# A layer of linear attention and a routed expert FFN: logits from wider projections, the first shared tile at the end of stage A, router steps between low parts

### What does this kernel compute?

```python
# attention: 16 heads of 16; q a softmax over its head's 16 columns (times 16 ** -0.5), k = exp(k);
# each bucket of 64 tokens reads the sum of all earlier buckets of its sequence
qkv = x @ W_qkv.T
den = einsum('bhnsd,bhnd->bhns', q, cumsum_of_k_before)
attn = einsum('bhnsd,bhnde,bhns->bhnse', q, cumsum_of_kv_before, 1 / maximum(den, 1e-6))
x = layernorm(x + attn @ W_out.T)
# FFN: one shared expert, and the best 2 of 8 for every token
logits = x @ router_w.T + router_b
routing = softmax(logits)
sel_w, sel_idx = top_k(routing, 2)
sel_w = sel_w / sel_w.sum()
y = ffn_shared(x) + sum_k sel_w[k] * ffn[sel_idx[k]](x)   # ffn: gelu(x @ w1.T + b1) @ w2.T + b2, 256 -> 1024 -> 256
x = layernorm(x + y)
```

### Which lines change?

- The router's weights, with the mean over the inputs taken out, stand as eight more columns in the weights of q (x times them) and, multiplied by the output weights, in the output projection. The eight columns of their sum, times the reciprocal deviation, plus the bias, are the logits; the transposes of the normalised rows, their copy and the logits products go. The pipeline is one step shorter.
- ScalarE does the first four chunks of shared tile 0 ahead of the last layer norm of stage A, with GELU's table loaded before; TensorE no longer waits for the logits before tile 0.
- The router's steps stand between the low parts of tiles 0 and 1; the softmax is replaced by a power on GpSimd, and the rank matmuls move into tile 1 and banks of their own.
- The expert numbers of the half tiles are loaded in TensorE's registers during the first two routed tiles and ahead of the last one.

```diff
+RW = D + EXPERTS
...
 EPS = 1e-5
-A_LAG = 5
...
-        PRE, TOT = bank[4], bank[5]
+        RB_PS = X2B[:, (2 + KC) * EXPERTS:(3 + KC) * EXPERTS]
+        MEAN_PS, R0_PS, RW_PS = X2B[:, 0:EXPERTS], X2B[:, EXPERTS:2 * EXPERTS], X2B[:, 2 * EXPERTS:(2 + KC) * EXPERTS]
+        PRE, TOT = bank[6][:, 0:n_te], bank[7][:, 0:n_te]
...
-                if live(t, 4):
-                    wait(pe, s_x2, t - 3)
-                    wait(pe, s_lgo, t - 4)
-                    for g in range(KC):
-                        mm = pe.transpose(X2B[:, g * P:(g + 1) * P], x2[k % 2][:, g * P:(g + 1) * P], ident)
-                    mm.then_inc(s_x2T, 1)
+            def router_weights():
+                pe.wait_ge(s_rw, 16)
+                for c in range(KC):
+                    mm = pe.matmul(MEAN_PS, const[:, C_ONE:C_ONE + P], rw[:, c, :], start=(c == 0), stop=(c == KC - 1))
+                mm.then_inc(s_mean, 1)
+            def router_out():
+                pe.wait_ge(s_wrows, 16)
+                for k in range(KC):
+                    for c in range(KC):
+                        mm = pe.matmul(RW_PS[:, k * EXPERTS:(k + 1) * EXPERTS], wout_rows[:, c, k * P:(k + 1) * P],
+                                       rwc[:, c, :], start=(c == 0), stop=(c == KC - 1))
+                mm.then_inc(s_rwp, 1)
             def step(t, k):
...
-                    mm.then_inc(s_lg, 1)
                 if live(t, 0):
                     wait(pe, s_xl, t + 1)
                     wait(pe, s_qsub, t)
-                    project(Q[:, 0:D], k, 0, D).then_inc(s_q, 1)
+                    if not (isinstance(t, int) and t < 2):
+                        wait(pe, s_rx, t)
+                    q_end = D if isinstance(t, int) and t == 0 else RW
+                    project(Q[:, 0:q_end], k, 0, q_end).then_inc(s_q, 1)
                     wait(pe, s_vc, t)
                     if isinstance(t, int) and t == 0:
                         pe.wait_ge(s_init, 2)
-                    project(KV[:, :], k, D, 3 * D).then_inc(s_kv, 1)
-                    turn_x2(t, k)
+                    project(KV[:, :], k, RW, RW + 2 * D).then_inc(s_kv, 1)
+                    if isinstance(t, int) and t == 0:
+                        pe.wait_ge(s_rwc, 1)
+                        project(R0_PS, k, D, RW).then_inc(s_r0, 1)
                 if live(t, 1):
...
-                        pe.wait_ge(s_w0, 48)
+                        pe.wait_ge(s_w0, 32)
+                        pe.wait_ge(s_rwo, 1)
                     wait(pe, s_aTe, t - 1)
                     wait(pe, s_res, t - 2)
                     for g in range(KC):
-                        mm = pe.matmul(WO[:, 0:D], attnT[k % 2][:, g * P:(g + 1) * P], wout[:, g, :],
+                        mm = pe.matmul(WO[:, 0:RW], attnT[k % 2][:, g * P:(g + 1) * P], wout[:, g, :],
                                        start=(g == 0), stop=(g == KC - 1))
                     mm.then_inc(s_wo, 1)
-                if not live(t, 0):
-                    turn_x2(t, k)
+                if isinstance(t, int) and t == 1:
+                    router_out()
             pe.wait_ge(s_const, 16)
+            router_weights()
...
-                    if ranks and f == FC // 2:
+                    if ranks and f == 0:
                         pe.wait_ge(s_hot, 1)
-                        pe.matmul(PRE[:, 0:n_te], const[:, C_TRI:C_TRI + P], r_tmp[0], start=True, stop=True)
-                        pe.matmul(TOT[:, 0:n_te], const[:, C_ONE:C_ONE + P], r_tmp[0], start=True, stop=True)\
+                        pe.matmul(PRE, const[:, C_TRI:C_TRI + P], hot, start=True, stop=True)
+                        pe.matmul(TOT, const[:, C_ONE:C_ONE + P], hot, start=True, stop=True)\
                             .then_inc(s_rank, 1)
                 wait(pe, s_yo, 2 * i)
-                if ranks:
-                    pe.wait_ge(s_ranked, 1)
...
                                            stop=(f == FC - 1 and src is hl))
-                    along(f)
+                    if along is not None:
+                        along(f)
+                    elif isinstance(n, int) and n < 2 and f % 2 == 0:
+                        single_base[FULL + 4 * n + f // 2] = expert_base(FULL + 4 * n + f // 2)
...
-                last, base = expert_base(FULL - 1), expert_base(FULL)
+                last = expert_base(FULL - 1)
+                single_base[SLOT_TILES - 1] = expert_base(SLOT_TILES - 1)
                 tile(HEAD + FULL - 1, (HEAD + FULL - 1) % 2, FULL - 1, base=last,
-                     along=lambda f: single_hidden(FULL, base, f))
-                following = expert_base(FULL + 1)
+                     along=lambda f: single_hidden(FULL, single_base[FULL], f))
                 for n in range(FULL, SLOT_TILES):
-                    ahead = None
                     for f in range(FC):
-                        single_out(n, base, f)
+                        single_out(n, single_base[n], f)
                         if n + 1 < SLOT_TILES:
-                            single_hidden(n + 1, following, f)
-                        if f == FC // 2 and n + 2 < SLOT_TILES:
-                            ahead = expert_base(n + 2)
-                    base, following = following, ahead
+                            single_hidden(n + 1, single_base[n + 1], f)
             def first(tile):
-                pe.wait_ge(s_lgo, TILES)
                 pe.wait_ge(s_wl, W_CHUNKS)
-                tile(0, 0, None, ranks=True)
-                tile(1, 1, None)
+                tile(0, 0, None)
+                tile(1, 1, None, ranks=True)
                 tile(2, 0, None)
...
+                if isinstance(t, int) and t == TILES + 2:
+                    act.wait_ge(s_res, TILES)
+                    act.wait_ge(s_wl, W_CHUNKS)
+                    tile(0, 0, None, 0, FC // 2)
                 if live(t, 1):
...
+                if isinstance(t, int) and t == TILES:
+                    act.activation(warm[:], const[:, C_NEG:C_NEG + 1], ACT.Gelu_apprx_tanh)
...
-                act.wait_ge(s_lgo, TILES)
-                act.wait_ge(s_wl, W_CHUNKS)
-                tile(0, 0, None)
+                tile(0, 0, None, FC // 2, FC)
                 tile(1, 1, None)
                 tile(2, 0, None)
...
+                    if not (isinstance(t, int) and t == 0):
+                        dve.tensor_copy(xr[k % 4][:, D:RW], Q[:, D:RW]).then_inc(s_rx, 1)
                     wait(dve, s_qmax, t + 1)
...
-                if live(t, 5):
-                    wait(dve, s_lg, t - 4)
-                    row = logits[:, t - 5, :] if isinstance(t, int) else \
-                        logits[:, bass.ds(t - 5, 1), :].rearrange("p a e -> p (a e)")
-                    dve.tensor_tensor(row, X2B[:, D:D + EXPERTS], const[:, C_RB:C_RB + EXPERTS], ALU.add)\
-                        .then_inc(s_lgo, 1)
                 if live(t, 3):
...
                     dve.tensor_scalar(shift[o], mv[o][:, 0:1], rstd[o], -1.0, ALU.mult, ALU.mult).then_inc(s_shift, 1)
+                    row = logits[:, t - 3, :] if isinstance(t, int) else \
+                        logits[:, bass.ds(t - 3, 1), :].rearrange("p a e -> p (a e)")
+                    dve.scalar_tensor_tensor(row, s[o][:, D:RW], rstd[o], RB_PS,
+                                             ALU.mult, ALU.add).then_inc(s_lgo, 1)
                 if live(t, 1):
...
+                    wait(dve, s_lgo, t - 3)
+                    dve.tensor_tensor(s[k % 2], WO[:, 0:RW], xr[(k - 2) % 4], ALU.add).then_inc(s_res, 1)
                     wait(dve, s_res, t - 1)
-                    dve.bn_stats(stats, s[k % 2]).then_inc(s_st, 1)
+                    dve.bn_stats(stats, s[k % 2][:, 0:D]).then_inc(s_st, 1)
                     wait(dve, s_rstd, t - 3)
                     wait(dve, s_st, t - 1, alone=True)
                     dve.bn_aggr(mv[k % 2], stats).then_inc(s_mv, 1)
+                if isinstance(t, int) and t == 0:
+                    dve.wait_ge(s_r0, 1)
+                    dve.tensor_copy(xr[0][:, D:RW], R0_PS).then_inc(s_rx, 1)
+                if isinstance(t, int) and t == 1:
+                    dve.wait_ge(s_rwp, 1)
+                    dve.tensor_copy(wout[:, :, D:RW], RW_PS.rearrange("p (c e) -> p c e", c=KC)).then_inc(s_rwo, 1)
...
                 .then_inc(s_init, 1)
+            dve.wait_ge(s_mean, 1)
+            dve.tensor_copy(RB_PS, const[:, C_RB:C_RB + EXPERTS])
+            dve.scalar_tensor_tensor(rwc, MEAN_PS.unsqueeze(1).to_broadcast([P, KC, EXPERTS]), -1.0 / D, rw[:],
+                                     ALU.mult, ALU.add).then_inc(s_r, 1)
+            dve.wait_ge(s_r, 2)
+            dve.tensor_copy(wqkv[0][:, :, D:RW], rwc).then_inc(s_r, 1)
+            dve.wait_ge(s_r, 3)
+            dve.tensor_tensor(wqkv[1][:, :, D:RW], rwc, wqkv[0][:, :, D:RW], ALU.subtract).then_inc(s_rwc, 1)
             dve.wait_ge(s_const, 16)
...
             rev = const[:, C_REV:C_REV + EXPERTS].unsqueeze(1).to_broadcast([P, TILES, EXPERTS])
```

(128 more changed lines are left out.)

52 lines of the change are left out of this document (26 added, 26 removed).

### What does the profiler show before the change?

The page is one execution under the profiler, slowest core; times in us unless marked ns, Lnnn a source line. Parts: engine busy times, 40 slices in busy tenths (PEclk is TensorE's granted clock), DMA queues, the critical chain, the costliest instruction groups (busy, mean ns, idle before and its releaser), DMA issues.

```text
span 789.5 us, 22426 instructions
## 1 busy us (share of the span) xinstructions
PE 754.0 (96%) x6508; PEld 625.3 (79%) x6509; DVE 372.1 (47%) x1025; ACT 465.4 (59%) x1045; POOL 398.4 (50%) x457
## 2 busy tenths in 40 slices
PE   4999999999799999999999999999999999999985
PEld 2777777777578888888888888888888888778875
DVE  3667666666574333334343333334333333333574
ACT  4787887877435555555555555555555545655664
POOL 2788888887238787023343433343333333223364
PEclk9999999999699999999999999999999999999998
DMA  7777777786349998334444334444333334333843
GB/s 228 222 260 239 258 228 249 236 256 199 121 120 281 251 276 227 75 49 67 67 67 59 55 59 60 67 67 67 59 57 60 59 59 68 46 52 62 234 124 117
DMA packets 135037, 106.71 MB, mean 135 GB/s; under 512 B 71376, under 2 KB 124368, under 8 KB 134992
## 3 DMA queue, kind: packets, MB, share of 16 engines
q1 hardware_dynamic: 121696, 88.37, 41.3%
q0 software_dynamic: 13296, 17.77, 13.7%
HBM read 49.73 MB, written 42.87 MB: 117 GB/s over the span
## 4 chain that ended last, share of the span: by engine, by line
PE 85%; DVE 7%; issue 3%; POOL 2%; ACT 2%; DMA 1%; SPq 0%; DVEq 0%; POOLq 0%; ACTq 0%
PE bank L650 28%; PE bank L669 27%; PE bank L559 8%; PE bank L550 5%; PE bank L697 4%; PE bank L683 3%; PE bank L619 3%; PE bank L609 3%; DVE region L1083 2%; PE bank L590 1%; DVE region L1127 1%; PE bank L570 1%; ACT region L803 1%; PE bank L579 1%; DMA const<-in_const 1%
## 5 line engine op out<-in xcount | busy, mean ns | idle before, releaser
L816 ACT ACTIVATE region<-bank,b 128x256 f32<-128x256 f32 (+1 forms) x448 | 202.8, 453 | 251.3 <-PE bank L650 186.8
L669 PE MATMUL bank<-weights,region 128*128 (+1 forms) x2256 | 257.6, 273 | 4.4 <-DVE region L1083 4.3
L650 PE MATMUL bank<-region,weights 128*128 128x256 bf16 x2256 | 259.2, 276 | 1.5 <-issue 0.4
L1083 DVE TENSOR_TENSOR region<-region 128x512 bf16<-128x512 f32 (+1 forms) x224 | 146.1, 652 | 230.3 <-ACT region L803 230.3
L650 PEld LDWEIGHTS bank<-region,weights 128*128 (+1 forms) x2256 | 219.7, 99 | 35.5 <-issue 5.1
L669 PEld LDWEIGHTS bank<-weights,region 128*128 128x128 bf16 x2256 | 218.0, 98 | 35.0 <-DVE region L1083 7.2
L1265 POOL DMA_INDIRECT residual_rows<-region,row_slot x71 | 113.9, 1604 | 145.1 <-DVE region L1115 128.7
L803 ACT ACTIVATE region<-region 128x512 bf16<-128x512 f32 (+1 forms) x224 | 131.7, 588 | 5.5 <-PE bank L669 3.7
L1250 POOL TENSOR_SCALAR row_slot<-mark,const 128x1 int32<-128x1 f32 x71 | 24.5, 350 | 125.5 <-DMA residual_rows<-region,row_slot 83.7
L559 PE MATMUL bank<-region 128*128 128x512 bf16 (+1 forms) x384 | 70.3, 335 | 8.3 <-DMA const<-in_const 8.3
L1196 POOL TENSOR_TENSOR weights<-region,weights 128x1152 f32 (+1 forms) x32 | 75.9, 2373 | 0.0
(11 more groups left out here) (127 smaller groups left out, 656.2 us busy)
## 6 DMA issues: line engine op xcount, KB each, us to landing
region<-in_ffn SPq DMA_DIRECT2D x32, 576.0 KB, 4.1
slot_rows_split<-zero SPq DMA_DIRECT2D x31, 286.5 KB, 3.9
region<-token_rows_split SPq DMA_DIRECT2D x16, 512.0 KB, 7.1
region<-residual_rows SPq DMA_DIRECT2D x27, 256.0 KB, 5.7
region<-in_b SPq DMA_DIRECT2D x40, 128.0 KB, 3.2
region<-in_xT SPq DMA_DIRECT2D x16, 256.0 KB, 4.2
region<-in_x SPq DMA_DIRECT2D x32, 128.0 KB, 4.0
token_rows_split<-region SPq DMA_DIRECT2D x32, 128.0 KB, 3.7
```

Source lines behind the costliest of these rows:

```text
L650: mm = pe.matmul(H[f % 4][:, 0:TILE], weights(part * ALL_W + c * FF + f * P, P), XT[p][:, xpart * KC + c, :], start=(m == 0 and c == 0), s ...
L669: mm = pe.matmul(Y[h][:, 0:D], src[:, f, h * P:(h + 1) * P], w2, start=(f == 0 and part == 0 and src is hh), stop=(f == FC - 1 and src is hl))
L816: act.activation(hf[f // 2 % 2][:, f % 2, columns(n)], H[f % 4][:, 0:width], ACT.Gelu_apprx_tanh, bias=bias).then_inc(s_g, 1)
L1083: dve.tensor_tensor(hl[:, 2 * g:2 * g + 2, columns(n)], hf[g % 2][:, :, columns(n)], hh[:, 2 * g:2 * g + 2, columns(n)], ALU.subtract).the ...
```

### How long did it take before?

| | before |
|---|---|
| time, median of 3 | 791.03 us (788.95 to 791.35) |
| the profiled execution | 791.41 us, its span 789.5 us |
| TensorE busy, whole span | 754.0 us, 96% |
| 40 to 200 us: TensorE, GpSimd, ScalarE, VectorE busy | 157.99, 132.24, 125.78, 107.49 of 160 us |
| 200 to 210 us: TensorE busy, granted clock | 7.50 of 10 us, 0.56 |
| 210 to 220 us | 8.13 of 10 us, 0.76 |
| 250 to 300 us | 50.0 of 50 us, 1.00 |
| chain that ended last | PE 85%, DVE 7%, issue 3% |

### Faster or slower?

Faster: a run takes 2.5% less time than it did.

| | before | after |
|---|---|---|
| time, median | 790.95 us (788.95 to 791.35) | 770.07 us (769.73 to 773.47) |
| ratio | | 0.9753, 95% interval 0.9738 to 0.9768 |
| the profiled execution's span | 789.5 us | 768.4 us |
| third tile's q product starts | 20.98 us | 20.07 us |
| last output projection ends | 198.47 us | 189.29 us |

The table is read downwards by its differences: stage A ends 9.2 us earlier, the way from there to tile 3 is 8.6 us shorter (48.15 us before, 39.55 after), tiles 3 to 10 take the same, the routed tiles and half tiles are 3.3 us shorter, and the end is unchanged. That is the whole 21.1 us of the spans. Of the 9.2 us, 0.9 us are there by the third tile's q product; the part on the start says why they aren't the change's.

A forecast was written before the change was run, and what follows sets the result against it. The prediction took TensorE to bound stage A at 5.6 us a tile. Its terms, 791 - 15 (stage A) - 9 (seam) - 1 (half tiles) + 1.5 (start), gave 767.5; it predicted 768 us, range 758 to 779.

The forecast's parts named there:

- the seam: From stage A's last output projection to shared tile 3: 9 of the 17 us lost there expected back.
- the half tiles: In the half tiles, expert numbers are only loaded elsewhere: about 1 us gained.
- stage A: TensorE bounds its tiles; removed transposes and logits products bring 5.6 us a tile to 5.1: 0.5 x 30 tiles = 15 us.
- The start: At the kernel's start, two more loads, a product and five VectorE steps to wait for: 1.5 us lost.
- The other side: GpSimd-VectorE-ScalarE cycle stays 5.6 us, router's steps cancel tile 0's earlier start: 793 us; within 0.3% 0.04, slower 0.03.

### Why was the prediction right, and where it missed?

The kernel was forecast at 768 us with 758 to 779, and took 770.07 us, 20.9 us less than before. The mechanisms of the seam and of the half tiles held, that of stage A didn't. That the sum still came out within 3 us is in part luck, as its terms were off on both sides: stage A with its start brought 9.2 us of 13.5, the seam 8.6 of 9, the half tiles 3.3 of 1.

**What made it faster.** Three parts, read between fixed marks in the two traces: stage A ends 9.2 us earlier, the stretch from there to shared tile 3 is 8.6 us shorter, the routed tiles and half tiles 3.3 us shorter. Of the 9.2 us, 8.3 come behind the third tile's q product, and they have one main cause: the four logits products of each tile stood on the round that sets stage A's pitch. That round goes from the q product over VectorE's maximum and subtraction and ScalarE's five instructions after exp(q) to the copy of v, and over the context product and two pairs of transposes to the next q product. It took 5.73 us with the logits products in it and 5.39 without them.

**The step that failed: two transposes and four logits products fewer per tile take 0.95 us off TensorE, leave it near 4.75 us and bring the pitch from 5.6 to 5.1.** 15 us were forecast for stage A. Over the 27 tiles from the fifth to the last, the pitch fell from 5.77 to 5.47 us on average, 7.9 us in all. The 5.6 us were read too low, from a count of 25 instructions in 140 us; single tiles were 5.73 us apart. The step took TensorE alone for the bound, and summed busy times of instructions that overlap. From start to start the logits products took 0.37 us and the transposes 0.34, together 0.71 instead of 0.95, and only the first stood on the round; the transposes ran in time that the round left over. The q and key/value products took 2.06 us from start to start instead of 1.95. So TensorE's own work fell by 0.6 us, to 5.07 and not to 4.75, and by the same figures it had been 5.67 us before (an estimate), hardly under the round's 5.73; the round fell by 0.34 us only and alone set the new pitch. Three runs show the round. With two transposes per tile put back, those 27 tiles took 1.8 us more where the old ones had been, and 4.8 us more between the context product and the q product, where the logits products had been. With ScalarE's two writings of the normalised rows moved behind the copy of v, which takes them out of the round, the pitch fell to 5.07 us and the time to 761.98 us, 8 us under the change; nothing was removed from any engine. The pitch of 5.1 that was forecast needs that move too.

**The start: 1.5 us lost were forecast, about 0.5 were.** TensorE's first projection did start later, at 8.87 us instead of 8.28, but the third tile's q product started 0.9 us earlier in the profiled executions, at 20.07 us instead of 20.98. That is the clock's doing and not the change's: the traces' own record of the clock begins with the higher level, at 13.6 us after and at 16.9 before, and ahead of that point the products follow each other at half the pace (0.22 us from one to the next of 264 columns, 0.11 behind it). In two profiled executions with the same start (with tile 0 put back, and with the half tiles' loads put back) the record begins at 18.3 and 17.8 us, and the third q product starts at 22.12 and 21.89, 1.1 and 0.9 us later than before. Half of the difference in the record's begin taken off, 0.5 us are left as the start's own cost, an estimate.

**The seam: 9 of 17 us were forecast back, 8.6 came.** This step was right. Tile 0 follows the last projection at once instead of 7.2 us later. With tile 0 put back behind the logits, the kernel took 774.96 us, and the stretch to tile 3 was 5.7 us longer: 4.4 us of waiting, and then 48 products in 7.55 us instead of 5.40, of which the shorter waits behind them gave a part back. ScalarE's table load, 1.28 us, stood behind the first products there, but no wait of TensorE ended with it. The Trainium skill, "ScalarE: Activation LUTs", section "What ACT_TABLE_LOAD costs", has about 1283 ns for the load itself, and this trace agrees; the about 1380 ns of a drain that it adds don't show in it, as the next ACTIVATE starts 0.02 us after the load's end. For the products, the Trainium skill, "TensorE: Matmul & The Clock Gate", section "Part 1: The HAM clock gate", says that TensorE's clock halves to 1.2 GHz when it idles and comes back to 2.4 GHz under work; the trace agrees: after the wait of 4.4 us the granted clock was 0.58 from 195 to 200 us, and in the changed kernel, without the wait, 1.00. Of the other 2.9 us of the seam's gain, 2.8 are a shorter way from the last projection to the last logits, which TensorE waited for in that run and before: 4.4 us instead of 7.2, without the last transposes and logits products. From tile 0's first product to tile 3's it took 40.9 us with tile 0 put back and 41.0 before, so the router's new order, its shorter list and the moved matmuls for the ranks gave nothing on balance in that kernel. What they are worth with tile 0 early wasn't run apart.

**What the seam still loses** is 8.1 us: 39.55 us for three tiles that need 31.44. The largest pieces are in tile 2. Its second half waits 3.0 us for VectorE, which works through the slots and the experts' numbers first, and then takes 6.90 us. With the experts' numbers moved behind tile 2's low parts the time stayed the same, 771.74 us: tile 3 then started 1.1 us nearer to the last projection but waited 3.4 us for its data, whose load stands behind four others that wait for the slots.

**The half tiles: 1 us was forecast, 3.3 came.** The term for loading the numbers elsewhere was mis-sized. With a load in the middle of each half tile TensorE stands still for 0.54 to 0.60 us there; the trace with the loads put back shows six such stops, 3.3 us in all. The eight loads in the first two routed tiles cost less: these tiles took 22.7 us instead of 21.4, and the rest up to the last shared tiles 367.8 instead of 372.4. With the loads put back alone, the whole part took 393.8 us again, as before the change.

**The other side** was that the round stays at 5.6 us without the removed work, and the router's steps take back the early start. Half of the first part held: stage A's pitch was indeed set by a round across the engines, but the round goes through TensorE and had contained part of what was removed. The second part didn't: the router's steps took back little of the early start.

### What carries over to other kernels?

A pipelined loop over several engines can have an engine that looks 96% busy and still isn't the bound. Follow one round from an instruction to the same one of the next tile, over the last releaser at each step, and add from start to start; work that is removed counts only if it stands on that round, and only down to the next bound, and busy times of overlapping instructions don't add up. Then look for what stands on the round by order alone, without being needed by it: here moving two ScalarE instructions was worth 8 us, about as much as the removed products and transposes together. When one wait is taken away, look at what ends next there: in stage A it was TensorE's own work, 0.3 us a tile behind, and in the seam a transfer, whose wait took the whole gain.

### What did the hardware show that was not expected?

A power on GpSimd costs by the column. On 128x1 elements it took 0.55 us; the new one, on 128x32, is in the timeline of the kernel after:

```profile
201.68 5.44 POOL L1258 TENSOR_TENSOR small<-const,small 128x32 f32<-128x32 f32 x1 [5.88 <-DVE small L1005]
```

That is (5.44 - 0.55) / 31 = 0.16 us a column, an estimate from these two sizes alone. VectorE had enough else to do that it waited only 0.83 us for the power. An addition of 128x256 elements on GpSimd took 0.73 us.

The first tiles vary between executions, by TensorE's clock. The second tile's 12 q and key/value products in the kernel after, and then with tile 0 put back behind the logits:

```profile
15.00 2.13 PE L569 MATMUL bank<-region 128*128 128x264 bf16 x12
```

```profile
15.86 3.32 PE L569 MATMUL bank<-region 128*128 128x264 bf16 x12
```

In the other profiles they took 2.13, 2.62, 2.99 or 3.13 us, and the third q product started between 19.8 and 22.1 us. The granted clock in the view is 1.00 in all of these stretches, but it is counted as full where the trace has no record of it, and the record begins only at 11.7 to 18.3 us. The products change at just that point: with tile 0 put back it begins at 18.26 us, and the products of 264 columns ahead of it stand 0.22 us apart, from start to start, where in the kernel after, whose record begins at 13.58 us, they stand 0.11 us apart. So TensorE works at the lower of its two levels until then. The profiles whose record begins by 13.6 us have the third q product at 19.79 to 20.16 us, those of the changed kernels from 17.2 us on at 21.89 to 22.12. A difference of 2 us between executions of one kernel can come from this alone; single terms of that size are better read between marks inside the traces than from medians.
